# Turning the input rows of score and routed units by 32x32 block transposes and SBUF-to-SBUF transfers instead of matmuls

### What does this kernel compute?

```python
# x: (16, 512, 512); every product is float32
def ffn(x, W1, b1, W2, b2):                       # score units: one batch of 512 rows, 1024 hidden
    return silu(layernorm(x) * g + be @ W1 + b1) @ W2 + b2 + x
y = ffn(x, ...) * convolution(ctx)                # stage A
x1 = x + ffn(y, W2a, b2a, W2b, b2b)               # stage B: score units
h = layernorm(x1)
scores = h @ w_router                             # stage B: ranking of the 512 tokens of a batch
sel = the 256 rows of h with the highest scores
out = x1 + h; out[sel] += sigmoid(score) * (gelu(sel @ W1 + b1) @ W2 + b2)   # stage C: routed units
```

### What does the change do?

Score units 2 to 15 and routed units 2 to 7 are turned without TensorE. Rows are loaded with 32 rows of each 128-column group per partition block, scaled by ScalarE (score units), turned by VectorE as 32x32 blocks, and moved to their partitions by 16 transfers inside SBUF. The high and low parts of `xT` then come from that buffer, in four pieces by k, once the last up product has read `xT`. The layer norm sums of unit b+2 are taken behind the last hidden tile of unit b. The last routed unit does its last two down products row tile by row tile. The identity and the constants are loaded inside the setup instead of in a block of their own ahead of it, and the routed units' W1 is loaded in the last score unit instead of the first.

```diff
+    def down_last_two(self, pe, u):
+        pe.wait_ge(self.s_hid, self.tiles(u) + self.nf + 2)
+        for t in range(NT):
+            cut = slice(t * P, (t + 1) * P)
+            for f in (self.nf - 2, self.nf - 1):
...
+                    last = pe.matmul(self.acc[t][:, :], a, b, start=False, ...)
+            if t < NT - 1:
+                last.then_inc(self.s_sum, 1)
+            else:
+                last.then_inc(self.s_down, 2)
+class Turned:
+    def load(self, sp, rows):
+        for i in range(NT):
+            sp.dma_start(self.src[slice(32 * i, 32 * i + 32), :, :], rows(i)).then_inc(self.s_loaded, 16)
+    def blocks_turn(self, dve, tile, t):
+        src = tile.rearrange("p (b d) -> p b d", d=32)
+        out = self.blocks.rearrange("p (b t n) -> p b t n", t=NT, n=32)[:, :, t, :]
+        self.nc.vector.transpose(out, src).then_inc(self.s_blocks, 1)
+    def move(self, sp):
+        blocks = self.blocks.rearrange("p (k j n) -> p k j n", k=KC, j=4)
+        for i in range(NT):
+            for j in range(4):
+                sp.dma_start(self.moved[32 * j:32 * j + 32, :, i * P:(i + 1) * P],
+                             blocks[32 * i:32 * i + 32, :, j, :]).then_inc(self.s_moved, 16)
+    def input_hi(self, act, k):
+        self.nc.scalar.activation(self.ffn.xT[0][:, k, :], self.moved[:, k, :], ACT.Copy).then_inc(self.ffn.s_thi, 1)
+    def input_lo(self, dve, u, k):
+        dve.wait_ge(self.ffn.s_thi, self.ffn.rows(u) + k + 1)
+        self.nc.vector.tensor_tensor(self.ffn.xT[1][:, k, :], self.moved[:, k, :],
+                                     self.ffn.xT[0][:, k, :].bitcast(F32), ALU.subtract).then_inc(self.ffn.s_xT, 1)
 # stage B, sync, per unit b
             if first:
-                next_w1.load(sp)
+                load_rows(sp, b + 2)
             elif not last:
                 sp.wait_ge(s_r, NT * b)
                 sp.dma_start(Y[1 - par][:, :, :], one(y_dram, b + 1)).then_inc(s_yl[1 - par], 16)
+                sp.wait_ge(td.s_blocks, NT * b)
+                td.move(sp)
+                if not isinstance(b, int) or b < NB - 2:
+                    load_rows(sp, b + 2)
             else:
...
+                sp.wait_ge(ffn.s_xT, ffn.rows(b) + NT)
+                next_w1.load(sp)
 # stage B, ScalarE
-                if f in ((6, 7) if first else (5, 6)) and not last:
-                    hat_tile(b + 1, 1 - par, f - (6 if first else 5))
+                if beside and f in (0, 1):
+                    scale(b + 1, 2 * f)
+                    scale(b + 1, 2 * f + 1)
+            if beside:
+                act.wait_ge(ffn.s_up, ffn.tiles(b) + NF)
+                act.wait_ge(td.s_moved, 16 * 4 * NT * b)
+                for k in range(KC):
+                    td.input_hi(act, k)
+                return
 # stage B, VectorE
             for f in range(NF):
                 ffn.hidden_lo(dve, b, f)
+                if beside and f in (1, 2):
+                    for t in (2 * f - 2, 2 * f - 1):
...
+                        td.blocks_turn(dve, hats[:, t, :], t)
...
-                if not last and f == (4 if first else 2):
-                    dve.wait_ge(s_yl[1 - par], 16 * (i + par) + 16)
-                    ln0.dve(dve, Y[1 - par], b + 1)
+                if f == 7 and (not isinstance(b, int) or b < NB - 2):
+                    dve.wait_ge(ln0.s_shift, b + 2)
+                    dve.wait_ge(td.s_loaded, 16 * NT * (b + 1))
+                    ln0.dve(dve, Yt, b + 2)
             for t in range(NT):
-                ffn.input_lo(dve, b + 1, t)
+                if beside:
+                    td.input_lo(dve, b + 1, t)
+                else:
+                    ffn.input_lo(dve, b + 1, t)
 # stage B, TensorE (stage C likewise, with no turning behind its first unit)
-            for t in (0, 1):
-                transpose_routed(t) if last else transpose(b + 1, t)
+            if first or last:
...
+                for t in (0, 1):
+                    transpose_routed(t) if last else transpose(b + 1, t)
 # stage C, VectorE
+                if not first and not last and f == 3:
...
+                    for t in range(NT):
+                        td.blocks_turn(dve, sel[:, t, :], t)
 # stage C, TensorE
+            if last:
+                ffn.down_last_two(pe, q)
+                return
 # program
-        with nc.semaphore("ident_loaded") as s_id, nc.semaphore("const_done") as s_c, nc.Block() as block:
-            @block.sync
-            def _(sp):
-                sp.dma_start(ident[:, :], T["ident"]).then_inc(s_id, 16)
-                sp.wait_ge(s_id, 16)
```

More of the change, by code:

```diff
@@ L66 @@
 Stage = namedtuple("Stage", "sync gpsimd scalar vector tensor")
+CONSTANTS = (-0.5, EPS, 0.0)
 class LayerNorm:
@@ L275, in setup @@
 def setup(nc, T, weights, spectra, tables, fz, s_fz, b1, zhi, zlo, gpad, const, s_g2, X0, s_x0,
-          b_cols, s_bcols, ln0, b_b1, s_b_b1, ident):
+          b_cols, s_bcols, ln0, b_b1, s_b_b1, ident, s_id, s_const):
     with ExitStack() as ctx:
@@ L383, in _ @@
             m_pet.load(sp)
+            sp.dma_start(ident, T["ident"]).then_inc(s_id, 16)
             sp.dma_start(bp1[:, :], T["bp1"]).then_inc(s_in, 16)
@@ L452, in _ @@
                 swap(sp, q)
+            sp.wait_ge(s_id, 16)
             for n in range(RZ):
@@ L459, in _ @@
                 m_wp2.split_lo(pool, k, on=nc.gpsimd)
+            pool.wait_ge(s_const, len(CONSTANTS))
             ln0.pool(pool, 0)
@@ L558, in _ @@
         def _(dve):
+            for k, v in enumerate(CONSTANTS):
+                nc.vector.memset(const[:, k, :], v).then_inc(s_const, 1)
             nc.vector.memset(zero[:, :], 0.0).then_inc(s_zero, 1)
@@ L711, in bias_to_column @@
             def bias_to_column(c, out):
+                pe.wait_ge(s_id, 16)
                 pe.wait_ge(s_brow, 2 * c + 2)
@@ L778, with __init__ @@
 class Ffn:
-    def __init__(self, nc, room, nf, func, w1, w2, b1, units_before, tiles_before):
+    def __init__(self, nc, room, nf, func, w1, w2, b1, units_before, tiles_before, turned_before=0):
+        self.turned_before = turned_before
         self.nc, self.nf, self.func, self.w1, self.w2, self.b1 = nc, nf, func, w1, w2, b1
@@ L797, in rows, with turned @@
         return NT * (self.units_before + u)
+    def turned(self, u):
+        return NT * (self.turned_before + u)
     def tiles(self, u):
@@ L825, in down_product @@
         last.then_inc(self.s_down, 1)
+    def down_last_two(self, pe, u):
[3 more added lines that the diff above has]
+            for f in (self.nf - 2, self.nf - 1):
+                s = f % 2
+                terms = passes(self.hid[0][:, s, cut], self.hid[1][:, s, cut], self.w2[0][:, f, :], self.w2[1][:, f, :])
+                for n, (a, b) in enumerate(terms):
+                    last = pe.matmul(self.acc[t][:, :], a, b, start=False, stop=(f == self.nf - 1 and n == 2),
+                                     skip_group_check=True)
+            if t < NT - 1:
+                last.then_inc(self.s_sum, 1)
+            else:
+                last.then_inc(self.s_down, 2)
     def transpose(self, pe, src, ident, t):
@@ L848, in input_hi @@
     def input_hi(self, act, u, t):
-        act.wait_ge(self.s_t, self.rows(u) + t + 1)
+        act.wait_ge(self.s_t, self.turned(u) + t + 1)
         side = self.side[t % 2][:, :].rearrange("p (k n) -> p k n", k=KC)
@@ L871, in input_lo, with __init__ @@
                                      ALU.subtract).then_inc(self.s_xT, 1)
+class Turned:
+    def __init__(self, nc, sem, name, ffn, src, blocks, moved):
+        self.nc, self.ffn, self.src, self.blocks, self.moved = nc, ffn, src, blocks, moved
+        self.s_loaded = sem(f"{name}_rows_loaded")
+        self.s_blocks = sem(f"{name}_blocks_turned")
+        self.s_moved = sem(f"{name}_blocks_moved")
+    def load(self, sp, rows):
+        for i in range(NT):
+            at = slice(32 * i, 32 * i + 32)
+            sp.dma_start(self.src[at, :, :], rows(i)).then_inc(self.s_loaded, 16)
+    def blocks_turn(self, dve, tile, t):
[12 more added lines that the diff above has]
+        dve.wait_ge(self.ffn.s_thi, self.ffn.rows(u) + k + 1)
+        self.nc.vector.tensor_tensor(self.ffn.xT[1][:, k, :], self.moved[:, k, :], self.ffn.xT[0][:, k, :].bitcast(F32),
+                                     ALU.subtract).then_inc(self.ffn.s_xT, 1)
 def batches_loop(eng, body):
@@ L1403, in stage_b @@
 def stage_b(nc, sem, X, T, m_w1, m_w2, ffn, next_ffn, b1, s_b1, s_cols, next_w1, Y, s_ys, s_y0, s_sel,
-            y_dram, out, xs_dram, ident, ln0, hat, rk, rest, a_done):
+            y_dram, out, xs_dram, ident, ln0, hat, rk, rest, a_done, Yt, hats, blocks, moved):
     rest_sync, rest_outputs, rest_y, rest_inverse = rest
@@ L1408, in stage_b @@
     sel = Y[0]
+    td = Turned(nc, sem, "next", ffn, Yt, blocks, moved)
+    s_scaled = sem("rows_scaled_beside")
     s_vec, s_rv = sem("vectors_loaded"), sem("ranking_vectors_loaded")
@@ L1417, in stage_b, with load_rows @@
```

(165 more changed lines are left out.)

### What did one profiled run look like?

One profiled execution on the slowest core, in us unless ns is written; L12 is line 12 of the kernel. 1 busy time (PEld: TensorE's weight loads), 2 busy tenths in 40 slices (PEclk: granted clock), 3 DMA queues, 4 the chain that ended last, 5 costly groups with the idle time before them and its releaser, 6 DMA issues.

```text
span 2445.7 us, 30936 instructions
## 1 busy us (share of the span) xinstructions
PE 2385.4 (98%) x10756; PEld 1958.7 (80%) x10756; DVE 1479.9 (61%) x2670; ACT 945.3 (39%) x1531; POOL 517.1 (21%) x573
## 2 busy tenths in 40 slices
PE   7899999999999999999999999999999999999997
PEld 6578888888888887788888888888788888888885
DVE  5779999889999888576666666666431121122121
ACT  4444444444444444333433433433432222222221
POOL 1122112212112211244344344343110110011011
PEclk9999999999999999999999999999999999999999
DMA  5811111111111113422222222222220110111011
GB/s 201 276 29 57 62 51 42 42 42 54 63 51 42 42 43 108 167 87 87 103 86 86 103 86 86 103 86 93 102 53 1 34 34 19 15 34 31 3 18 18
DMA packets 86042, 167.53 MB, mean 69 GB/s; under 512 B 11713, under 2 KB 12201, under 8 KB 85983
## 3 DMA queue, kind: packets, MB, share of 16 engines
q1 hardware_dynamic: 76254, 141.53, 17.0%
q0 software_dynamic: 9728, 25.24, 4.5%
HBM read 97.17 MB, written 66.27 MB: 67 GB/s over the span
## 4 chain that ended last, share of the span: by engine, by line
PE 86%; DVE 3%; ACT 3%; issue 2%; DMA 0%; POOL 0%; ACTq 0%; SPq 0%; POOLq 0%; DVEq 0%
PE ffn_acc L821 41%; PE ffn_up L223 39%; PE ffn_side L223 4%; PE ffn_side L829 2%; DVE a_ta L1149 1%; DVE a_tb L1145 1%; ACT a_zs L1028 1%; ACT tokens L1021 1%; DVE ffn_xTl L870 1%; ACT ffn_xTh L851 0%; ACT ffn_up L839 0%; PE ffn_side L1399 0%; DMA a_zn<-zlo 0%; ACT ffn_hidh L845 0%; ACT spectra L194 0%
## 5 line engine op out<-in xcount | busy, mean ns | idle before, releaser
L821 PE MATMUL ffn_acc<-weights,ffn_hidh 128*128 128x512 f32 x2560 | 877.8, 392 | 1.0 <-DVE weights L200 1.0
L856 DVE TENSOR_TENSOR ffn_hidl<-ffn_up,ffn_hidh 128x512 fp32r<-128x512 f32 x384 | 263.3, 686 | 714.4 <-ACT ffn_hidh L845 714.3
L821 PEld LDWEIGHTS ffn_acc<-weights,ffn_hidh 128*128 128x128 f32 x2560 | 480.8, 188 | 99.3 <-DVE weights L200 1.4
L223 PE MATMUL ffn_up<-ffn_xTh,spectra 128*128 128x512 f32 x1536 | 518.4, 392 | 7.6 <-DVE ffn_hidl L856 4.7
L223 PE MATMUL ffn_up<-ffn_xTh,weights 128*128 128x512 f32 x1536 | 517.6, 391 | 0.0
L845 ACT ACTIVATE ffn_hidh<-ffn_up 128x512 fp32r<-128x512 f32 x384 | 229.7, 598 | 620.5 <-PE ffn_acc L821 617.9
L223 PE MATMUL ffn_up<-ffn_xTl,spectra 128*128 128x512 f32 x1024 | 399.7, 390 | 0.0
L821 PE MATMUL ffn_acc<-weights,ffn_hidl 128*128 128x512 f32 x1024 | 398.8, 389 | 0.0
L223 PEld LDWEIGHTS ffn_up<-ffn_xTh,spectra 128*128 128x128 f32 x1536 | 288.4, 189 | 68.0 <-DVE ffn_hidl L856 5.1
L223 PEld LDWEIGHTS ffn_up<-ffn_xTh,weights 128*128 128x128 f32 x1536 | 289.9, 189 | 61.8
L1149 DVE TENSOR_TENSOR a_ta<-a_ta,a_tb 128x512 f32<-128x512 f32 x288 | 229.1, 796 | 2.2
(11 more groups left out here) (152 smaller groups left out, 2636.6 us busy)
## 6 DMA issues: line engine op xcount, KB each, us to landing
y_mid<-tokens SPq DMA_DIRECT2D x32, 512.0 KB, 3.0
tokens<-y_mid SPq DMA_DIRECT2D x16, 1024.0 KB, 7.6
b_x<-in_x SPq DMA_DIRECT2D x16, 1024.0 KB, 5.5
out<-rk_u SPq DMA_DIRECT2D x16, 1024.0 KB, 4.2
tokens<-in_x SPq DMA_DIRECT2D x30, 512.0 KB, 7.1
tokens<-rows_by_rank SPq DMA_DIRECT2D x16, 512.0 KB, 4.3
weights_raw<-in_W SPq DMA_DIRECT2D x4, 1024.0 KB, 13.8
weights_raw<-in_W SPq DMA_DIRECT2D x8, 512.0 KB, 6.6
```

The lines of the kernel that those rows point to most:

```text
L223: op = pe.matmul(out, a, b, start=(n == 0), stop=(last and n == len(pairs) - 1))
L821: last = pe.matmul(self.acc[t][:, :], a, b, start=(f == 0 and n == 0), stop=(f == self.nf - 1 and n == 2), skip_group_check=True)
L856: self.nc.vector.tensor_tensor(self.hid[1][:, f % 2, :], self.up[f % 2][:, :], self.hid[0][:, f % 2, :].bitcast(F32), ALU.subtract)\
```

### How fast was the old version?

| what | value |
|---|---|
| time, median of 3 runs | 2445.39 us (2444.93 to 2447.02) |
| profiled execution: its own time, its span | 2447.48 us, 2445.7 us |
| busy over the span: TensorE, VectorE, ScalarE, GpSimd | 98%, 61%, 39%, 21% |
| granted TensorE clock, mean | 0.992 |
| TensorE busy in 1100 to 1296 us (stage B) | 196.00 of 196.00 us |
| TensorE busy in 2012 to 2352 us (stage C) | 340.00 of 340.00 us |
| VectorE busy in the same two stretches | 127.93 and 63.27 us |
| turning matmuls (`ffn_side` from `hat` and `tokens`) | 640, of which 256 are stage A's |
| spacing of matmuls in a down product (1289.63 to 1289.86 us) | 0.23 us |
| first TensorE matmul starts | 9.90 us |
| indirect stores of the last unit start | 2428.99, 2430.86, 2432.72, 2434.58 us |

### Did it help?

The kernel now needs 3.1% more time.

The kernel with the change takes 2522.41 us (2521.84 to 2523.92) against 2446.00 us (median of four runs), a ratio of 1.0313 (1.0296 to 1.0331): 76.4 us slower, where 2427 us was forecast. Two executions lie far above the others of the same kernel and stand in no ratio here: one of the kernel before (8750.88 us) and one of the last experiment (4823.66 us).

A forecast was written before the change was run, and what follows sets the result against it. TensorE was taken to bound stages B and C. From 2445.4 us, minus 35 for turning matmuls, plus 20 for the new wait, minus 4 at the two ends, gave about 2427 us, range 2410 to 2443.

The forecast's parts named there:

- Sixteen turning matmuls cost 1.75 us a unit: TensorE, stages B and C: 320 of 640 turning matmuls removed, sixteen in each of 20 units, saving 35 us.
- The layer norm sums, standing in front of the low parts: End of score units 1 to 13: sums delay xT to about 1297.1; TensorE waits about 1.5 us, giving back 20 us.
- Four low parts at about 0.62 us each: VectorE, end of score units 1 to 13: after sums and aggregation, four low parts of xT take about 0.62 us each.
- A wait costs its length: TensorE, end of score units 1 to 13: the wait of about 1.5 us was priced at 20 us over 13 units.
- The first transfer moves 2 us earlier, and the end 2 us: Kernel's two ends: first weight transfer from 3.03 to about 0.75 us, and last unit's indirect stores earlier; 2 us each.
- The strongest way to the other side: Score units: late GpSimd layer norm of unit b+2 delays ScalarE's scaling, 2.6 us in 13 units, 2461 us; slower overall 0.11.

The follow-up runs named there:

- the last experiment: Changed kernel with layer norm sums behind the low parts and GpSimd's adds ahead of its indirect stores, starting with the low parts: 2459.24 us, 1.0050 to the kernel before.

### Why was the prediction wrong?

The kernel was forecast at 2427 us, 18 us faster, and took 2522.41 us, 76.4 us slower. The main cause is a collision that the sum did not have. At the end of 13 score units VectorE makes the low part of xT (the next unit's turned input, kept as a high and a low part) by four subtractions. They now read both inputs from SBUF, and run while GpSimd adds a bias to four row tiles in SBUF. One of the four subtractions then took 5.8 us instead of 0.68 us, TensorE waited 6.5 us a unit (84.9 us in all), and its clock fell to half during the wait, which cost about 2.0 us more a unit. With the adds alone moved ahead, so that they ended 9 us before the subtractions began, the kernel took 2429.35 us: 93.1 us of loss were gone, and what was left lay 2.4 us from the forecast.

- *Sixteen turning matmuls cost 1.75 us a unit, 35 us in 20 units.* Right where it can be seen alone: the six routed units became 10.6 us shorter, 1.77 us each. In the score units it is hidden under the loss.
- *The layer norm sums, standing in front of the low parts, make TensorE wait 1.5 us in 13 units, which gives back 20 us.* The wait, its place and its units were right. With the collision away it measured 18.4 us, 1.42 us each. About 0.3 us a unit went beside it: stage B was then 1.8 us shorter than before (724.1 against 725.9 us), where 24.5 us taken out and 18.4 us of wait leave 6.1 us. Most of it is the restart: behind one wait of 1.41 us the third matmul started 0.25 us later than the wait and the spacing of 0.23 us give.
- *Four low parts at about 0.62 us each.* This is the step that failed. The duration was taken from rows in which one input came from PSUM (`ffn_side`). In the trace before the change, VectorE's work beside GpSimd's bias adds all had a PSUM input, and ran at 0.62 us a piece. The change moved the input to SBUF and the work's time onto the adds, and in 13 units the four took 7.58 us instead of about 2.5 us. The adds' burst of 5 us in every unit was not looked at, nor was the warning in the trace before: beside GpSimd's adds for the ranking, a VectorE operation that reads SBUF alone took 1.19 us instead of 0.29 us. The Trainium skill, "SBUF — State Buffer", section "Who interferes with whom", says that a VectorE instruction with two SBUF inputs contends with a GpSimd instruction that reads SBUF, and that one with at most one SBUF input does not, unless it runs in one of VectorE's 2-port modes; for the subtractions both halves agree with the traces (5.80 us against 0.62 us a piece). The same section says that the order of issue decides who blocks. There the trace differs, as far as its recorded starts show the order: the held subtraction started 0.32 us before the first add, and was held until after the fourth, while the adds lost nothing (4.91 us for four). With the adds begun 0.27 us behind the first subtraction, and no layer norm sums in front, both sides were drawn out (three subtractions to about 1.76 us, the four adds to 6.65 us).
- *A wait costs its length.* Not so for a long one: the 6.5 us waits were followed by slow matmuls, 0.43 us or less apart (in the two units read, twelve and fifteen of them at a granted clock of 0.62 and 0.54), about 26 us in all. With waits of 1.4 us the granted clock of stage B was 1.00.
- *The first transfer moves 2 us earlier, and the end 2 us.* The start gave 3.0 us (the first activation at 130.3 instead of 133.3 us; 128.5 to 131.0 us in the three other kernels with this start). The end gave 0.8 us: TensorE could not start the last two down products together before the last hidden tile's low part was done (a wait of 1.5 us), so the first row tile came only a little earlier.
- *The strongest way to the other side: the layer norm on GpSimd holds up ScalarE's scaling, for 2461 us.* It did not occur in the kernel with the change. It did when the sums were moved behind the low parts, so that nothing collided and TensorE did not stand still at the unit's end: ScalarE then waited 54.9 us for the layer norm, which stood behind GpSimd's stores and adds, and that kernel took 2424.45 us where 2406 us was expected.

### What carries over to other kernels?

When a change moves an operand of VectorE from PSUM to SBUF, its duration can no longer be taken from the old rows: look at what GpSimd does in the same microseconds, and place GpSimd's adds where VectorE reads from PSUM, or has slack. A wait of TensorE is to be priced with the slow matmuls that can follow it: here 2.0 us a unit behind 6.5 us. Where GpSimd's adds or VectorE's sums meet the operation that releases TensorE, moving one of them by a place in the order can be worth more than the matmuls saved (93.1 us against 35 us here). Then look for the next wait: a TensorE that no longer stands still can overtake another engine, as it did the layer norm on GpSimd.

### What did the runs show that was not expected?

- GpSimd's adds (1.25 us each) held one VectorE subtraction with both inputs in SBUF for 5.1 us through four adds in a row, and in another order held three of them for 1.1 us each, while the adds became 6.65 us instead of 5.05 us. GpSimd's indirect stores beside the same subtractions held none of them (at most 0.74 us).
- The granted clock fell in waits of 6.5 us. With waits of 1.8 us it fell in ten of 14 units, and only behind the wait (in one of them 1.00 during the wait, which ended at 1257.80 us, and 0.50 from 1259.0 to 1262.2 us); in the other four it stayed at 1.00, as it did with waits of 1.4 us.
- Before the change, from 1060 to 1690 us, 26 of the ranking's 56 VectorE operations on 128x128 values in SBUF ran beside GpSimd's adds for the ranking and took 1.19 us, the 30 others 0.29 us. It cost nothing there, as TensorE did not wait for VectorE in that stretch.
- A 32x32 block transpose of 128x512 float32 values took VectorE 0.68 us, and the sixteen transfers of 64 KB landed 2.0 us after issue in the median; TensorE waited for neither.
